# Mixture of experts behind attention: rows scattered batch by batch into a region per expert, instead of one routing of all tokens after the loop

## The chip, the cores and the metric

The kernel runs on one core of a Trainium2 chip. The number is the device time of one execution in microseconds (us). The kernel before was timed three times: 361.39 us median, 360.55 to 363.15. One more execution was recorded by the profiler; it took 361.52 us. Its recorded instructions cover a span of 359.8 us, and all times of the trace are counted from the start of that span.

Engines: PE is TensorE (matrix multiplies and transposes), DVE is VectorE, ACT is ScalarE, POOL is GpSimd, SP is SyncE, which here only issues transfers (DMAs). Each engine runs its own list of instructions in order; semaphores hold an instruction back until others are done.

## The reference

Eight batches of 256 tokens, 128 channels each. Per batch: layer norm, modulation, banded attention with 16 heads of 8 channels, a gated residual, a second layer norm; then each token goes through 2 of 8 experts.

```
x = x + ga * attention(layernorm(x) * (1 + ca) + sa)
h = layernorm(x) * (1 + cb) + sb                       # h2 in the kernel
logits = h @ gate                                      # 8 experts
w, sel = top_k(logits, 2);  w = softmax(w)
g, u = h @ experts_w1[e], h @ experts_w3[e]            # 128 -> 512
out  = sum over the token's 2 experts of w_e * ((silu(g) * u) @ experts_w2[e])
x = x + gb * out
```

The 2048 tokens make 4096 (token, expert) rows. The kernel sorts them by expert into tiles of 128 rows of one expert each. For any routing 39 tiles are enough.

## The kernel before

**Attention.** A loop over steps runs the batches as a pipeline of eight pairs `j` of heads per step. In step s, PE computes the scores of batch s for the row maxima (`scores_A`), DVE takes the maxima (`row_max`, L819), PE computes the transposed scores of batch s-1 (`scores_B`), ACT takes the exponentials (L428), POOL cuts the band out (`mask_probs`, L589), and PE weighs the values (`weigh_values`, L1183) into `psO`. SP moves q and k of a later batch into stacked form (`move_part`, L287 and L291): in step s those of batch s+3, after the scores that used the same buffer. Pieces written by their order in the code set what each engine does; there is no scheduler.

**Late stages.** Batch b is normalised and transposed in step b+2. In step b+3 it goes through `project_out` (PE), `gate_attn` (DVE, L854), `x1_sum` (POOL, L619), `ln2_stats` (DVE, L876), `ln2_rstd` (POOL, L624), `ln2_normalise` (DVE), `h2_scale` and `h2_shift` (POOL). DVE, POOL and PE have these pieces in their lists between row maxima, masks and scores. SP then stores the batch's h2 to HBM. In step b+4 the logits follow and `top2` (DVE, L897 to L919). Step 8 is the first without scores of a new batch, so the loop's last four steps only empty the pipeline.

**Routing.** After the loop all 2048 tokens are routed at once. PE sums how many rows of each expert come before each row (L1268 to L1270). DVE turns this in a chain of dependent steps (L975 to L992) into a place for each row, writes one-hot tables (L996, 32 times L1000), PE multiplies them (32 times L1277) to invert the permutation, and DVE makes of it the row lists `gat_idx` and `sca_idx` and the expert of each tile, `tile_e`.

**Drain.** 39 tiles run in a pipeline. POOL gathers the 128 rows of a tile from HBM by an indirect DMA (`gather`, L695), four tiles ahead. PE transposes them (`xs_T`, L1289), multiplies by w1 and w3 (`up`, L1297, 16 passes), DVE multiplies the halves (`gate_hidden`, L1030), PE multiplies by w2 (`down`, L1307, 8 passes), ACT copies the result (`y_copy`, L497), and POOL scatters it to HBM (`scatter`, L700). PE's list is up(n+1), xs_T(n+2), down(n). For each tile DVE copies w1 and w2, and ACT w3, of the tile's expert out of a copy of all experts in SBUF, which SP loads in steps 2 to 5. The buffers of the drain are rings of three.

**Tail.** SP loads the scattered rows back, DVE and ACT weigh the two rows of each token, POOL adds the residual, SP stores the result.

Of the kernel before, what the change touches and what calls it, by code (L numbers as in the profile page):

```python
# [25 lines left out]
P = 128  # L26
ALU = mybir.AluOpType
ACT = mybir.ActivationFunctionType
AX = mybir.AxisListType
# [28 lines left out]
def adaln_attention_moe(nc, x, wq, bq, wk, bk, wv, bv, wo, bo, gate, w1, w2, w3, c, wmod, out):  # L58
# [7 lines left out]
    TRING = 3  # L66
    ROUND = 1.5 * 2.0 ** 23
    assert L == 2 * P and C == P and NTILE % TRING == 0

    with ExitStack() as ctx:  # L70
# [8 lines left out]
        h2_d = nc.dram_tensor("h2_d", [B * L, C], F32, kind="Internal").ap()  # L79

        y_d = nc.dram_tensor("y_d", [TOPK * NTOK + NTILE * P, C], F32, kind="Internal").ap()
# [4 lines left out]
        w2_sb = sb("w2_sb", [P, E, NC, C])  # L86
# [6 lines left out]
        iota_c = sb("iota_c", [P, P], BF16)  # L93
        iota_p = sb("iota_p", [P, 1])
        iota_kt = sb("iota_kt", [P, TOPK * NT])
        dump_row = sb("dump_row", [P, NTILE])
        iotas = sb("iotas", [P, 256], I32)
# [6 lines left out]
        ntile_e = sb("ntile_e", [P, 3, E])  # L104
        upto = sb("upto", [P, 4, 2 * E])
        gat_idx = sb("gat_idx", [P, NTILE], I32)
        sca_idx = sb("sca_idx", [P, NTILE], I32)
        te_cmp = sb("te_cmp", [1, NTILE, E])
        te_sum = sb("te_sum", [1, NTILE])
        tile_e = sb("tile_e", [1, NTILE], I32)  # L110
        wts = sb("wts", [P, 4, NT])
# [47 lines left out]
        h2 = sb("h2", [P, 2, 2, C])  # L159
# [11 lines left out]
        routing = qs[:].rearrange("p r q t -> p (r q t)")  # L171
        used_routing = [0]

        def routing_buf(dt, *dims):
            n = int(np.prod(dims)) * (2 if dt == F32 else 1)
            v = routing[:, used_routing[0]:used_routing[0] + n]
            used_routing[0] += n
            v = v.bitcast(dt) if dt == F32 else v
            names = " ".join("abc"[:len(dims)])
            return v.rearrange(f"p ({names}) -> p {names}", **{k: d for k, d in zip("abc", dims)})  # L180

        place = routing_buf(F32, NT, E)
        picked = routing_buf(F32, TOPK, NT, E)
        pos = routing_buf(F32, 5, TOPK * NT)
        inv = routing_buf(F32, 5, NTILE)
        inv_rhs = routing_buf(BF16, 2, TOPK * NT, NTILE)
        inv_sel = routing_buf(BF16, TOPK * NT, NTILE)


        moe = kd[:].rearrange("p r h q t -> p (r h q t)").bitcast(F32)  # L190
        used_moe = [0]

        def moe_buf(n):
# [1162 lines left out]
```

## Time and profile before

| | |
|---|---|
| median of 3 runs | 361.39 us (360.55 to 363.15) |
| profiled execution | 361.52 us, span 359.8 us |
| attention at full rate, steps 3 to 7 | 40 to 160 us |
| step 8 and the last steps | 160 to 193 us |
| routing of all tokens | 193 to 208 us |
| first `up` of the drain | 212.7 us |
| 39 tiles, first to last copy of a result | 219.8 to 336.7 us |
| read-back, weighing, store | 337 to 359.8 us |

A row of a timeline or of the chain of waits gives the start, the duration and the line of an instruction or of several in a row. The chain of waits goes back from the last instruction to what released it, so a piece in it lies on the path that sets the end. The view by windows gives the time that each engine was busy in a stretch; an engine busy for nearly all of it sets its length.

### The profile page before, as it was taken

How to read it: one execution, taken by the hardware profiler on the slowest of the kernel's cores; microseconds unless marked ns; L12 is line 12 of the kernel's file. 1: busy time of each engine (PE TensorE's matmuls, PEld its weight loads, DVE VectorE, ACT ScalarE, POOL GpSimd, SP SyncE). 2: the span in 40 equal slices, each digit the busy share in tenths (PEclk: the TensorE clock that was granted, in tenths of full speed). 3: DMA queues.
4: the chain of work that ended last, by engine and by line, in shares of the span. 5: the costliest groups of instructions: out<-in, count | busy, mean ns of one | idle time of the engine just before them, and what ended most of it. 6: DMA issues, size and time to landing. Idle time of an engine off the chain costs nothing. (4 is left out here: it accounts for less than half of the span.)

```text
span 359.8 us, 6884 instructions
## 1 busy us (share of the span) xinstructions
PE 282.9 (79%) x2281; PEld 206.1 (57%) x2281; DVE 228.2 (63%) x573; ACT 185.5 (52%) x406; POOL 179.1 (50%) x269
## 2 busy tenths in 40 slices
PE   3578799999998999998632549999799989899300
PEld 2134355455554555554331349999799989899300
DVE  5648887888897898883468945444345445444064
ACT  7422677767676766668300144454555545455150
POOL 4120344456565656567520254666766666665321
PEclk9999999999999999999955558999999999999955
DMA  3932222737264633100000010111111111112182
GB/s 91 174 65 66 66 89 70 223 80 233 72 202 118 208 95 101 33 18 1 16 15 15 0 36 17 46 44 46 44 38 39 44 46 37 45 45 38 49 236 88
DMA packets 36243, 26.89 MB, mean 75 GB/s; under 512 B 4088, under 2 KB 31752, under 8 KB 36208
## 3 DMA queue, kind: packets, MB, share of 16 engines
q1 hardware_dynamic: 32368, 20.48, 21.0%
q0 software_dynamic: 2496, 5.12, 5.5%
q10 hardware_dynamic: 1344, 0.86, 1.3%
q8 instruction: 18, 0.29, 0.3%
q14 instruction: 17, 0.14, 0.1%
HBM read 15.41 MB, written 4.67 MB: 56 GB/s over the span
## 5 line engine op out<-in xcount | busy, mean ns | idle before, releaser
L819 DVE TENSOR_REDUCE negm<-psA 128x4 f32<-128x1024 f32 x64 | 78.2, 1223 | 14.2 <-PE psA L1141 13.2
L428 ACT ACTIVATE probs<-psB 128x512 f32<-128x512 f32 x128 | 71.1, 593 | 21.4 <-PE psB L1163 21.1
L700 POOL DMA_INDIRECT y_d<-kd,sca_idx x39 | 43.5, 1114 | 36.6 <-ACT kd L497 31.2
L589 POOL TENSOR_SCALAR_AFFINE_SELECT probs<-probs 128x512 f32<-128x512 f32 x64 | 39.1, 634 | 42.3 <-ACT probs L428 42.2
L1297 PE MATMUL psA<-kd,probs 128*128 128x128 f32 x416 | 54.6, 287 | 5.3 <-issue 3.0
L1297 PEld LDWEIGHTS psA<-kd,probs 128*128 128x128 f32 x416 | 51.0, 200 | 7.9 <-issue 4.1
L1138 PE MATMUL psA<-kd,qs 96*128 96x512 bf16 x128 | 47.5, 395 | 1.5 <-DVE negm L819 1.5
L695 POOL DMA_INDIRECT kd<-h_d,gat_idx x39 | 38.6, 989 | 18.5 <-issue 8.5
L1163 PE MATMUL psB<-qs,kd 98*128 98x256 bf16 x256 | 45.1, 273 | 1.5 <-ACT probs L428 1.0
L1307 PE MATMUL psM<-probs,kd 128*128 128x128 f32 x312 | 41.3, 275 | 0.4 <-ACT kd L497 0.4
L1030 DVE TENSOR_TENSOR kd<-psA,kd 128x512 f32<-128x512 f32 x26 | 18.0, 692 | 32.9 <-PE psA L1297 23.0
L1307 PEld LDWEIGHTS psM<-probs,kd 128*128 128x128 f32 x312 | 37.9, 192 | 0.6 <-DVE kd L1030 0.6
L1183 PE MATMUL psO<-probs,vx 128*32 128x256 f32 x512 | 37.2, 388 | 0.3 <-POOL probs L589 0.3
L501 ACT COPY probs<-w_sb 128x512 f32 x39 | 24.1, 619 | 22.9 <-issue 13.4
L1141 PE MATMUL psA<-mask_b,ident_b 128*128 128x256 bf16 x128 | 35.8, 280 | 0.0
L1163 PEld LDWEIGHTS psB<-qs,kd 98*128 98x128 bf16 x256 | 23.2, 99 | 14.9 <-ACT probs L428 4.7
L1297 PE MATMUL psB<-kd,probs 128*128 128x128 f32 x208 | 26.0, 278 | 1.7 <-issue 1.5
L1037 DVE COPY probs<-w_sb 128x512 f32 x39 | 17.2, 440 | 15.8 <-PE psM L1307 13.3
L1138 PEld LDWEIGHTS psA<-kd,qs 96*128 96x128 bf16 x128 | 12.8, 100 | 23.2 <-issue 10.4
L1297 PEld LDWEIGHTS psB<-kd,probs 128*128 128x128 f32 x208 | 24.2, 192 | 2.8 <-issue 2.1
L497 ACT COPY kd<-psM 128x128 f32<-128x128 f32 x39 | 10.3, 265 | 24.6 <-PE psM L1307 24.4
L1030 DVE TENSOR_TENSOR kd<-psB,kd 128x512 f32<-128x512 f32 x13 | 9.0, 692 | 19.4 <-PE psB L1297 13.9
(185 smaller groups left out, 405.8 us busy)
## 6 DMA issues: line engine op xcount, KB each, us to landing
w_sb<-in_L_ffn_experts_w_dram SPq DMA_DIRECT2D x12, 512.0 KB, 4.9
kd<-parts SPq DMA_DIRECT2D x96, 32.0 KB
qs<-parts SPq DMA_DIRECT2D x42, 64.0 KB
mod_sb<-mod_d SPq DMA_DIRECT2D x8, 320.0 KB, 5.3
probs<-y_d SPq DMA_DIRECT2D x8, 256.0 KB, 4.9
h_d<-h SPq DMA_DIRECT2D x8, 128.0 KB, 1.9
out_dram<-probs SPq DMA_DIRECT2D x4, 256.0 KB, 2.3
x_sb<-in_L_attn_x_dram SPq DMA_DIRECT2D x1, 640.0 KB, 10.0
```

What stands on the lines that cost most here:

```text
L428: nc.scalar.activation(probs[:, kt, n % PRING], psB[:, kt, :].rearrange("p (h q) -> p h q", h=H2), ACT.Exp).then_inc(s["exped"], 1)
L589: nc.gpsimd.affine_select(out=u, in_=u, compare_op=ALU.is_ge, fill=0.0, base=0, pattern=[[0, 2 * H2], [-sign, P]], channel_multiplier=sign ...
L695: pool.indirect_dma_start(xs[:, r], None, h2_d, bass.IndirectOffsetOnAxis(ap=gat_idx[:, n:n + 1], axis=0)).then_inc(gathered[r], 16)
L700: pool.indirect_dma_start(y_d, bass.IndirectOffsetOnAxis(ap=sca_idx[:, n:n + 1], axis=0), ys[:, r], None).then_inc(scattered[r], 16)
L819: nc.vector.tensor_reduce(negm[:, b % 2, :, :, j], psA[:, n % 2].rearrange("p q (h k) -> p q h k", h=H2), AX.X, ALU.max, negate=True).then ...
L1030: nc.vector.tensor_tensor(hid[:, r], psU[r], gate_act[:, r], ALU.mult).then_inc(s["hid_ready"], 1)
L1138: nc.tensor.matmul(psA[:, n % 2, qt, :].rearrange("p (h k) -> p h k", h=H2), qs[0:SROWS, r, j, qt * P:(qt + 1) * P], kd[0:SROWS, r, :, j, ...
L1141: last = nc.tensor.matmul(psA[:, n % 2, qt, :].rearrange("p (h k) -> p h k", h=H2)[:, :, off:off + P], ident_b[:], mask_b[:, qt], start=Fa ...
L1163: last = nc.tensor.matmul(psB[:, kt, h * L:(h + 1) * L], kd[0:SROWS + H2, r, h, j, kt * P:(kt + 1) * P], qs[0:SROWS + H2, r, j, :], start= ...
L1183: last = nc.tensor.matmul(psO[32 * g:32 * g + 32, half, :], vx[:, b % VRING, kt, j, h, :], probs[:, kt, j, h, :], start=(piece == 0), stop ...
L1297: last = nc.tensor.matmul(ps[:, k * P:(k + 1) * P], w[:, r, k * P:(k + 1) * P], xsT[:, r], start=True, stop=True)
L1307: last = nc.tensor.matmul(psY, hid[:, r, k * P:(k + 1) * P], w2_t[:, r, k * C:(k + 1) * C], start=(k == 0), stop=(k == NC - 1))
```

## The change

Routing is taken apart by batch. An expert has a region of 2176 rows in HBM (`xs_d`), written in order of arrival; seven further tiles of blank rows lie behind the regions. A row has 129 words: 128 of h2 and the number of the row of `y_d` that the expert's result goes to. Before, all rows of `xs_d` are written as blanks by 18 DMAs of SP (`fill_blanks`, 17 of 528 KB and one of 462 KB), four each in steps 0 to 3 (and the extra one), one in step 4, behind the moves of q and k that these steps issue.

- PE adds the counts of a batch behind its logits (`rank_rows`: two small matmuls), DVE makes the row numbers of it (`place_rows`: three small operations), SP copies h2 (`copy_h2`), and POOL issues four indirect DMAs a batch (`put_rows`), two for each of the two experts of a token.
- `put_rows` of batch 0 stands in step 6, of batch 1 in step 7, of batches 2, 3 and 4 in step 8, of 5, 6 and 7 in the drain. The loop ends with step 8.
- After five batches 13 full tiles exist whatever the routing is. `early_list` (DVE, step 8) names their experts and first rows; `late_list` (DVE, in the drain behind tile 7) those of the other 26.
- The drain loads a tile's rows by one direct DMA of SP (`load_xs`, ring of five), and w2 from HBM for each tile (`load_w2`); w2 is no longer copied by DVE. It has no gathers, no one-hot tables and no inverse.
- What batches 5 to 7 still lack is done in the drain at fixed tiles. `psG` and `psU` have two buffers instead of three. The exponentials of the mixing weights run on ACT at tile 13.

```diff
+            def fill_blanks(q):
+                if q == 0:
+                    sp.wait_ge(s["blank_ready"], 2)
+                    sp.dma_start(xs_d[E * CAP:XROWS].rearrange("(n p) w -> p n w", p=P), blank[:, E:]).then_inc(s["blanked"], 16)
+                sp.dma_start(xs_d[0:E * CAP].rearrange("(e q p) w -> q p e w", e=E, p=P)[q], blank[:, 0:E]).then_inc(s["blanked"], 16)
...
+            def load_w2(n):
+                if n >= TRING:
+                    sp.wait_ge(s["y_ps"], n - TRING + 1)
+                e = sp.value_load(tile_e[0:1, bass.ds(n, 1)], min_val=0, max_val=E - 1)
+                sp.dma_start(w2_t[:, n % TRING].rearrange("p (k c) -> p k c", c=C),
+                             w2[bass.ds(e, 1)].rearrange("e (k p) c -> p (e k) c", p=P)).then_inc(w2_in[n % TRING], 16)
+            def load_xs(n):
+                if n >= XRING:
+                    sp.wait_ge(scattered[(n - XRING) % TRING], 16 * ((n - XRING) // TRING + 1))
+                row = sp.value_load(tile_row[0:1, bass.ds(n, 1)], min_val=0, max_val=XROWS - P)
+                sp.dma_start(xs[:, n % XRING], xs_d[bass.ds(row, P), :]).then_inc(xs_in[n % XRING], 16)
...
-            for step in range(-AHEAD, B + 4):
+            for step in range(-AHEAD, B + 1):
...
+                if step >= 0:
+                    for q in range(4 * step, min(4 * step + 4, CAP // P)):
+                        fill_blanks(q)
...
+            for n in range(NTILE):
+                if n + TRING < NTILE:
+                    if n + TRING == NEARLY:
+                        sp.wait_ge(s["list_ready"], 4)
+                    load_w2(n + TRING)
+                if n + XRING < NTILE:
+                    if n + XRING == NEARLY:
+                        sp.wait_ge(s["list_ready"], 4)
+                        for done, count in xs_put_by(B):
+                            sp.wait_ge(done, count)
+                    load_xs(n + XRING)
...
+            def put_rows(b):
+                r = b % PAYRING
+                pool.wait_ge(s["dest_ready"], 2 * b + 2)
+                if b == 0:
+                    pool.wait_ge(s["blanked"], 16 * (CAP // P + 1))
+                for k in range(TOPK):
+                    if k == 1:
+                        pool.wait_ge(h2_copied[r], 16 * (b // PAYRING + 1))
+                    for t in range(2):
+                        pool.indirect_dma_start(xs_d, bass.IndirectOffsetOnAxis(ap=dest[:, b, k, t:t + 1], axis=0),
+                                                pay[:, r, k, t], None).then_inc(xs_put[r], 16)
...
+                    if j == 0 and 0 <= step - 6 <= B - 6:
+                        put_rows(step - 6)
+                    if j == 2 and step == B:
+                        put_rows(3)
+                    if j == 6 and step == B:
+                        put_rows(4)
...
             for n in range(NTILE):
-                if n + TRING + 1 < NTILE:
-                    pool.wait_ge(s["xsT_ps"], n + 1)
-                    gather(n + TRING + 1)
+                if n == 2:
+                    ln2_rstd(B - 1)
+                if n == 3:
+                    put_rows(B - 3)
+                if n == 6:
+                    put_rows(B - 2)
+                if n == 8:
+                    put_rows(B - 1)
                 scatter(n)
...
+            def place_rows(b):
+                dve.wait_ge(s["rank_ps"], b + 1)
...
+                nc.vector.tensor_reduce(dest[:, b], picked[:, b % 2], AX.X, ALU.max).then_inc(s["dest_ready"], 1)
...
+            def late_list():
+                dve.wait_ge(s["count_ps"], 2)
+                up_to(1, count_at(B - 1))
+                list_done(nc.vector.scalar_tensor_tensor(out=jump[:, 3], in0=upto[:, 0, E:], scalar=-float(P), in1=jump[:, 2], op0=ALU.mult, op1=ALU.add))
+                tile_list(NEARLY, NLATE, jump[:, 3])
...
+                if n == 7:
+                    place_rows(B - 1)
+                    late_list()
+                    mix_logits()
```

**POOL, step 6.** Before, from the part of q and k (L594) to the scale of h2 (L631):

```order
L594 TENSOR_TENSOR parts<-resid,parts 128x2x256
L619 TENSOR_TENSOR x_sb<-t,x_sb 128x256
L589 AFFINE_SELECT probs<-probs 128x4x128 x2
L624 TENSOR_TENSOR rs<-ve,neghalf 128x2
L589 AFFINE_SELECT probs<-probs 128x4x128 x2
L631 TENSOR_TENSOR h2m<-xn,mod_sb 128x128 x2
```

Now (`parts` is L640, `x1_sum` L665, the masks L635, `ln2_rstd` L670, `h2_scale` L677):

```order
L640 TENSOR_TENSOR parts<-resid,parts 128x2x256
L699 DMA xs_d<-pay,dest 18304x129 x4
L665 TENSOR_TENSOR x_sb<-t,x_sb 128x256
L635 AFFINE_SELECT probs<-probs 128x4x128 x2
L670 TENSOR_TENSOR rs<-ve,neghalf 128x2
L635 AFFINE_SELECT probs<-probs 128x4x128 x2
L677 TENSOR_TENSOR h2m<-xn,mod_sb 128x128 x2
```

The four DMAs of `put_rows(0)` stand ahead of `x1_sum` and of every mask of the step. Step 7 has the same with `put_rows(1)`.

**POOL, step 8.** Before, from the last masks of step 7 (pairs 6 and 7 of batch 6) to the last of step 8 (pairs 6 and 7 of batch 7):

```order
L589 AFFINE_SELECT probs<-probs 128x4x128 x2
L619 TENSOR_TENSOR x_sb<-t,x_sb 128x256
L589 AFFINE_SELECT probs<-probs 128x4x128 x2
L624 TENSOR_TENSOR rs<-ve,neghalf 128x2
L589 AFFINE_SELECT probs<-probs 128x4x128 x2
L631 TENSOR_TENSOR h2m<-xn,mod_sb 128x128 x2
L604 TENSOR_SCALAR den<-emin,npad 128x2x2x4 x2
L589 AFFINE_SELECT probs<-probs 128x4x128 x2
L639 TENSOR_TENSOR h<-h2m,mod_sb 128x128 x2
L613 TENSOR_TENSOR x_sb<-x_sb,mod_sb 128x128 x2
L589 AFFINE_SELECT probs<-probs 128x4x128 x2
```

Now (L659 is `xg`, L650 `pad_term`, L686 `h2_shift`):

```order
L635 AFFINE_SELECT probs<-probs 128x4x128 x2
L699 DMA xs_d<-pay,dest 18304x129 x4
L665 TENSOR_TENSOR x_sb<-t,x_sb 128x256
L635 AFFINE_SELECT probs<-probs 128x4x128 x2
L699 DMA xs_d<-pay,dest 18304x129 x4
L670 TENSOR_TENSOR rs<-ve,neghalf 128x2
L635 AFFINE_SELECT probs<-probs 128x4x128 x2
L677 TENSOR_TENSOR h2m<-xn,mod_sb 128x128 x2
L650 TENSOR_SCALAR den<-emin,npad 128x2x2x4 x2
L635 AFFINE_SELECT probs<-probs 128x4x128 x2
L686 TENSOR_TENSOR pay<-h2m,mod_sb 128x128 x2
L699 DMA xs_d<-pay,dest 18304x129 x4
```

Twelve DMAs now stand ahead of the last masks of batch 7, which follow behind `xg`, the next row.

**PE, the start of the drain.** Now, from the last weighing of values (L1319) on; L1343 is `project_out`, L1370 the logits, L1329 `o_T`, L1437 `xs_T`, L1445 `up`, L1335 `attn_T`, L1455 `down`:

```order
L1319 MATMUL psO<-probs,vx 32x256 x20
L1343 MATMUL psM<-wo_sb,aT 128x128 x2
L1370 MATMUL psM<-gate_sb,h2T 128x8 x2
L1329 MATMUL psO<-ident,oS 128x128 x4
L1437 MATMUL psB<-ident,qs 128x128 x2
L1445 MATMUL psA<-qs,kd 128x128 x16
L1437 MATMUL psB<-ident,qs 128x128
L1335 MATMUL psO<-ident,attn 128x128 x2
L1455 MATMUL psB<-kd,qs 128x128 x4
```

Before, between the weighing and the first `up` stood four steps of late stages, the ranks (L1268) and the 32 matmuls of the inverse (L1277). Now the late stages of batches 5 to 7 follow between the tiles, as `attn_T` does here.

## Rows read from the trace of the kernel before

**Rows 1.** Windows: stretch, us; busy us of PE, PEld, DVE, ACT, POOL; clock, DMA, GB/s.

```profile
127.00:160.00 33.00, 32.70 (x305) 18.42 (x305) 28.97 (x70) 21.61 (x47) 19.83 (x37) 1.00 0.22 55
160.00:177.00 17.00, 14.54 (x159) 7.15 (x158) 7.54 (x30) 11.45 (x24) 11.28 (x21) 1.00 0.03 10
177.00:212.40 35.40, 12.04 (x67) 8.81 (x64) 26.47 (x123) 4.39 (x9) 9.34 (x13) 0.55 0.04 11
...
219.00:337.00 118.00, 110.24 (x939) 106.15 (x937) 54.18 (x110) 61.40 (x149) 75.79 (x72) 1.00 0.16 41
```

**Rows 2.** Chain of waits, routing and first tiles: start us, duration us, what.

```profile
193.93 0.18 DVE ntile_e L975
...
201.42 4.96 PE psM L1277 x32
...
209.54 2.34 DMA kd<-h_d,gat_idx
...
212.67 6.08 PE psA L1297 x32
...
218.85 0.89 PE psM L1307 x8
```

**Rows 3.** Chain of waits, one tile in the middle of the drain.

```profile
266.67 1.79 PE psB L1297 x16
268.45 0.11 PE psO L1289
268.56 0.89 PE psM L1307 x8
269.46 0.47 issue
```

**Rows 4.** POOL in steps 6 to 8: start us, duration us of the row.

```profile
131.06 0.73 POOL L619 TENSOR_TENSOR x_sb<-t,x_sb 128x256 f32<-128x256 f32 x1 [0.44 <-DVE t L854]
...
146.87 0.73 POOL L619 TENSOR_TENSOR x_sb<-t,x_sb 128x256 f32<-128x256 f32 x1 [1.11 <-DVE t L854]
...
173.98 1.22 POOL L589 TENSOR_SCALAR_AFFINE_SELECT probs<-probs 128x512 f32<-128x512 f32 x2 [1.65 <-ACT probs L428]
```

**Rows 5.** DVE in steps 6 and 7.

```profile
133.44 0.48 DVE L876 BATCH_NORM_STATS2 stats<-x_sb 128x6 f32<-128x128 f32 x2
...
149.70 0.47 DVE L876 BATCH_NORM_STATS2 stats<-x_sb 128x6 f32<-128x128 f32 x2
```

**Rows 6.** PE behind the last mask.

```profile
175.26 1.93 PE L1183 MATMUL psO<-probs,vx 128*32 128x256 f32 x32 [0.32 <-POOL probs L589]
```

**Rows 7.** POOL, two of five gathers in a row, and DVE beside the first.

```profile
210.80 1.19 POOL L695 DMA_INDIRECT kd<-h_d,gat_idx  x1 [0.30 <-issue]
212.30 0.94 POOL L695 DMA_INDIRECT kd<-h_d,gat_idx  x1 [0.30 <-issue]
...
210.75 0.42 DVE L1038 COPY probs<-w_sb 128x512 f32 x1
```

**Rows 8.** Lines L700 and L497: duration ns min/median/max, first to last start us.

```profile
L700 POOL DMA_INDIRECT y_d<-kd,sca_idx x39: 967/1121/1207, 220.3 to 337.3; - x39
...
L497 ACT COPY kd<-psM x39: 265/265/272, 219.8 to 336.7; 128x128 f32<-128x128 f32 x39
```

**Rows 9.** ACT at the start of the drain.

```profile
212.99 1.28 ACT L491 ACT_TABLE_LOAD   x1
```

**Rows 10.** SP and ACT in steps 1 to 3.

```profile
45.50 1.06 SPq L311 DMA_DIRECT2D mod_sb<-mod_d  x2
...
64.21 0.58 SPq L287 DMA_DIRECT2D qs<-parts  x1
...
73.04 1.07 ACT L428 ACTIVATE probs<-psB 128x512 f32<-128x512 f32 x2
```

**Rows 11.** DMA issues: KB each, median us from issue to landing.

```profile
h_d<-h SPq DMA_DIRECT2D x8, 128.0 KB, 1.9
```

**Rows 12.** Page: GB/s moved in 40 slices of 9.0 us.

```profile
GB/s 91 174 65 66 66 89 70 223 80 233 72 202 118 208 95 101 33 18 1 16 15 15 0 36 17 46 44 46 44 38 39 44 46 37 45 45 38 49 236 88
```

More of the change, by code:

```diff
@@ L447, in h2T_copy @@
                 nc.scalar.copy(h2T[:], late(b)[:, 0:L]).then_inc(s["h2T_ready"], 1)
-            for step in range(-AHEAD, B + 4):
+            for step in range(-AHEAD, B + 1):
                 has = lambda b: 0 <= b < B
@@ L924, in _ @@
+            def late_list():
[3 more added lines that the diff above has]
+                tile_list(NEARLY, NLATE, jump[:, 3])
+            for step in range(-AHEAD, B + 1):
                 if step == -1:
@@ L931, in _ @@
                         x1_last(step - 3)
-                    if j == 7 and has(step - 4):
+                    if j == 7 and step < B and has(step - 4):
+                        if step - 5 >= 0:
+                            place_rows(step - 5)
+                        logits_copy(step - 4)
                         top2(step - 4)
@@ L947, in _ @@
                         half_max(step - 1, 1)
+                    if j == 0 and step == B:
+                        place_rows(3)
+                        logits_copy(4)
+                    if j == 2 and step == B:
+                        top2(4)
+                    if j == 4 and step == B:
+                        place_rows(4)
+                        early_list()
                     if j == 1 and step > -AHEAD and has(step + AHEAD + 1):
@@ L1221, in logits, with rank_alone @@
                 last.then_inc(s["lg_ps"], 1)
-            for step in range(-AHEAD, B + 4):
+                if ranked is not None:
+                    rank_rows(ranked)
+            def rank_alone(b, count=False):
+                if count:
+                    take_late(b, ("rank_read", b + 1), ("list_steps", 1))
+                else:
+                    take_late(b, ("rank_read", b + 1))
+                rank_rows(b, count)
+            for step in range(-AHEAD, B + 1):
                 if step == -1:
@@ L1234, in _ @@
                         attn_T(step - 2)
-                    if j == 7 and step > B and has(step - 4):
-                        logits(step - 4)
                     if has(a):
@@ L1242, in _ @@
                         scores_B(prev, j, 0)
-                    if j == 6 and step <= B and has(step - 4):
-                        logits(step - 4)
+                    if j == 6 and step < B and has(step - 4):
+                        logits(step - 4, step - 5 if step >= 5 else None)
+                    if j == 0 and step == B:
+                        logits(4, 3)
+                    if j == 4 and step == B:
+                        rank_alone(4, count=True)
                     if j == 2 and has(nxt):
```

548 lines of the change are left out of this document (303 added, 245 removed).

## The prediction

> **What bounds the kernel now.** I read the windows first [rows 1]. From 127 to 160 us, at full rate of the attention, PE is busy 32.70 of 33 us and DVE 28.97: PE sets the pace, DVE is close behind, and POOL has time left (19.83). From 160 to 177, in step 8, no engine is full: POOL 11.28 of 17. From 177 to 212.4 PE works only 12.04 of 35.4 us, at a clock of 0.55; this is the stretch that the change is after. From 219 to 337 PE is busy 110.24 of 118.
>
> The chain of waits [rows 2] tells what fills the third stretch: from 193.93 on a chain of DVE steps of 0.18 us each, one-hot tables until PE's inverse starts at 201.42 and takes 4.96, more DVE steps, a gather that lands 2.34 us after 209.54, and the first two `up` from 212.67, 6.08 us for 32 matmuls, about half the pace of the drain (16 in 1.79 [rows 3]). The first `down` starts at 218.85.
>
> In the drain the chain runs through PE alone: 1.79 for `up`, 0.11 for `xs_T`, 0.89 for `down`, 2.79 together, and now and then a gap of 0.47 [rows 3]. The 39 copies of results run from 219.8 to 336.7 [rows 8], so a tile takes 116.9 / 38 = 3.08 us, 0.29 more than its matmuls.
>
> The result of the sum is set against the profiled execution, 361.5 us, which is 0.1 above the median of the three runs, so it holds for the median too.
>
> **Part 1: what goes.** All of the routing and the first gather, 193.9 to 212.7, leaves the path. That is nearly 19 us, but `down(0)` comes 19 us earlier only if nothing else holds it. What comes next is POOL.
>
> **Part 2: `put_rows` in steps 6 and 7.** The price of four indirect DMAs on POOL is not in the trace; the nearest rows are the gathers, 1.19 and 0.94 us with 0.30 ahead of each [rows 7], so 5.0 to 6.0 us for four. I take 5.5. These four stand ahead of `x1_sum`, which started at 131.06 in step 6 after 0.44 of idle time, so POOL was free at 130.6 [rows 4]. Now it is free at 136.1, `x1_sum` ends at 136.9, and DVE's `ln2_stats`, which started at 133.44 [rows 5], waits until then: 3.5 us. Behind it in DVE's list stand the row maxima that PE's scores wait for. In step 7 POOL was free at 145.8 (146.87 less 1.11), so `x1_sum` ends at 152.0 instead of 147.6; `ln2_stats` started at 149.70: 2.3 us. `place_rows` adds three small DVE operations in steps 5 to 7 each, 0.65 us by 0.18 and a gap, 2 us in all; DVE's slack in rows 1 hides a part, I take 1.5. Together 7.3 us at the start of step 8. Bounds: 0, if row maxima run far enough ahead, and 10, if the masks, which also stand behind, cost PE something too.
>
> **Part 3: `put_rows` in step 8.** Three of them, 16.5 us, stand ahead of the last masks, which ended at 175.2 (173.98 and 1.22 [rows 4]). From 160 to then POOL had some 4.7 us idle (15.2 less 11.28 without the one sum that came after). If it were all filled, the last masks would come 7.3 + 16.5 - 4.7 = 19.1 us later, if none of it, 23.8. I take 20.5, nearer to the first, as the DMAs wait for little: they end at 195.7. DVE's `early_list`, some 20 dependent steps of 0.2 us, lies beside this and is hidden; without that cover it would cost 4.
>
> Then 32 matmuls of the weighing, 1.93 at full clock [rows 6] and up to twice that if the clock has fallen in a step in which PE has little to do; `project_out`, logits, `o_T`, `xs_T`, and on DVE one `gate_attn` and the first copy of w1, about 4.5 us. First `up` at 202.8, and with 6.08 us for two of them, as in rows 2, `down(0)` at 208.9 against 218.85: **9.9 us gained**. Bounds: 19 (nothing lost in steps 6 and 7, step 8 at 187) and 3 (10 lost there, no idle time filled).
>
> **Part 4: the drain.** The tiles keep 3.08 us. To this come, in tiles 0 to 14, five things. First, 19 small matmuls of late stages, at 0.11 as the transpose in rows 3 and something for waits: 2.5.
>
> Second, `put_rows` of batches 5 and 6 stand ahead of scatters 3 and 6. From a `down` to the rows of the tile five later being in SBUF I add copy 0.27 and scatter, like the gather 2.34 to landing, then SP's issue, 0.58 as a move's, with 0.4 that I allow for reading the row number, and 1.9 for the load, as the store of h2 [rows 2, 8, 10, 11]: 5.5 us. PE wants them 3 x 3.08 - 1.0 = 8.2 us after that `down`, so 2.7 are free. POOL's own free time per tile is 3.08 - 1.12 [rows 8], nearly 2, so a put of 5.5 holds a scatter by 3.6 to 4: 1.3 lost, twice: 2.6.
>
> Third, `late_list`: 18 dependent DVE operations of 0.2 and a few larger, with `place_rows` 5 us ahead of `gate_hidden(8)`. DVE has 64 of 118 us free [rows 1], 1.6 a tile, and more without the copies of w2, so some 2.3 are hidden: 2.7 lost. After it SP may fetch tile 13, with `put_rows(7)` ended: 1 more.
>
> Fourth, the exponentials at tile 13: two table loads of 1.28 [rows 9], against 1 to 1.5 of slack: 1.
>
> Fifth, more DVE work at tiles 1 to 3: 0.5.
>
> That is 10.3. As the tile has 0.29 beyond its matmuls, some of it is made up behind each stall; I take **7 lost**, with 4 and 14 as ends (all slack used; a stall at each of these places in full).
>
> What else is removed there counts nothing: 39 gathers on POOL and the copies of w2 lie beside PE. What is added there, 256 KB of w2 and 64 KB of rows a tile, lies beside it too while the DMAs are at 0.16 of their time [rows 1]. In the tail, 2 KB runs instead of 512 B in the read-back: 0 to 1, taken as 0.
>
> **Sum.** 361.5 - 9.9 + 7 = 358.6, forecast **358.5 us**.
>
> One rule weighs on this. The gather at 210.80, beside DVE's copies of weights (one of 0.42 at 210.75), took 1.19 and the one at 212.30, behind them, 0.94 [rows 7]: the copies cost a POOL DMA 0.25. The Trainium skill, "SBUF — State Buffer", "Who interferes with whom", has it harder: a DVE copy in a mode that uses both ports takes the shared pair for the whole instruction and GpSimd is blocked meanwhile. By that, a copy could cost each DMA its whole 0.42, four DMAs beside copies would be 6.6 us instead of 5.5, and the sum would come to about 361, an estimate; the rows show a bit more than half of it.
>
> **Rivals.** A: the tile gets shorter. The 0.29 us over 2.79 may come from the gathers and the copies of w2, which go. Then 38 x 0.29 = 11 us are gained, and the stalls of part 4 count in full: 361.5 - 9.9 + 10.3 - 11 = 351. For it: the chain shows gaps without a releaser. Against: the gap is on PE's side, with DVE (54 of 118) and ACT (61) far from full [rows 1].
>
> B: the puts are hidden in steps 6 to 8. PE is the bound there, not DVE; if the row maxima absorb the wait and step 8 fills its idle time, the gain is up to 19: 361.5 - 19 + 7 = 349.5. Against: DVE has only 4 us free in 33.
>
> C: the blanks hold up the moves of q and k: slower. Before batch 3's last moves SP now issues nine blanks, 4.7 MB, from about 45.5 on [rows 10], in runs of 516 B. At 236 GB/s, the most that a slice shows [rows 12], they end at 65.4, about when the last move of batch 3 was issued (64.21), and the exponentials that follow at 73.04 are safe. The point is 25 us for them, 190 GB/s. At half of 236 the moves land near 86, and steps 2 and 3 add four more blanks each behind them: 8 to 13 us lost, about 367. For it: most slices move far less, and no row shows runs of 516 B.
>
> D: sP's chain sets the tile: slower. The 5.5 us of part 4 from `down` to rows must stay under 8.2. SP puts a w2 load of 256 KB ahead of each row load, and both share its queue. If the chain takes 9 us, a tile takes (9 + 1.0) / 3 = 3.33, and 38 tiles 9.5 us more: 368. Against: 2.7 us of room.
>
> E: not what it says. If the lists came so late that 13 tiles end before the next are known, the drain would split; the list is computed at tile 7 and wanted at tile 11, so this is only a part of the ends above.
>
> **How the numbers follow.** Forecast case, 355 to 362: 0.40, of which 0.16 lies below 357.9. A 0.16, B 0.10, C 0.16, D 0.12, others 0.06. A measurement of this kernel tells about 1% from no change, 357.8 to 365.0. Faster: 0.16 + 0.16 + 0.10 = 0.42. Same: 0.24 and a little of the others, 0.27. Slower: C, D and half of the others, 0.31. The range reaches to A and B on one side and to C and D on the other and takes in the ends of parts 2 to 4 but not both worst at once: 347 to 370; for the forecast case alone 355 to 362.
>
> **What would show it.** Step by step: `ln2_stats` of batch 3 near 137 and of batch 4 some 2 us late; POOL full from 168 to 196 with twelve DMAs ahead of the last masks; first `up` at 202 to 204, at low clock; `down(0)` near 209; copies of results 3.08 apart but for stalls at tiles 3, 6, 8 and 13 that add up to 7; last copy near 334. It is wrong if a tile takes 2.8 or 3.3 in the second half of the drain (A, D), if the exponentials after 73 come late (C), or if the last masks come before 190 (B).

## The result and the profile after

The changed kernel takes 392.06 us (median of 10 runs, 389.86 to 394.14), the kernel before 361.38: 1.085 times as long, with an interval of 1.082 to 1.088. The forecast was 358.5 in a range of 347 to 370. Ratios leave out executions that lie more than 1.5% above the fastest of their kernel, medians do not. The profiled execution took 387.64 us, with a span of 385.9, 26.1 more than before; the trace explains these, and the further 4.4 us up to the median stand in no trace.

Where the time went is told by a few moments that both traces show. "Batch n" is the start of the first exponential of that batch; "last mask" is the end of POOL's last mask, "copies" are those of the results of the 39 tiles.

| us | before | after | lengthened by | forecast |
|---|---|---|---|---|
| batch 4 | 110.95 | 144.87 | 33.9 | 0 |
| batch 4 to batch 7 | 50.0 | 57.1 | 7.0 | 7.3 (part 2) |
| batch 7 to last mask | 14.2 | 25.5 | 11.3 | 13.2 (part 3) |
| last mask to first `down` | 43.7 | 13.8 | -29.9 | -30.4 (part 3) |
| first to last copy | 116.9 | 121.3 | 4.4 | 7 (part 4) |
| last copy to the end | 23.0 | 22.2 | -0.8 | 0 |

All lines but the first are near the forecast. The first alone is more than the whole loss.

The page's slices of the kernel after (PE's busy tenths, the share of the DMA engines, GB/s, 40 slices of 9.6 us):

```profile
PE   4577988825689499979897558967799999999600
...
DMA  3922399997999979532001040244335454444372
GB/s 86 180 52 71 93 168 122 163 127 212 134 122 239 131 163 201 189 92 90 31 17 36 26 133 21 81 132 121 111 105 147 123 152 138 128 139 140 89 245 82
```

From the sixth slice to the sixteenth, 48 to 154 us, the DMA engines are full (9) in nine of eleven slices, and PE falls to 2 tenths in the ninth slice and to 4 in the fourteenth. The windows after, and behind them one of the kernel before (columns as in rows 1):

```profile
40.00:127.00 87.00, 65.34 (x486) 35.49 (x485) 48.87 (x91) 43.78 (x93) 30.06 (x51) 0.82 1.02 154
...
300.00:360.00 60.00, 59.27 (x529) 58.89 (x528) 23.07 (x41) 34.62 (x84) 20.11 (x22) 1.00 0.48 138
```

```profile
80.00:100.00 20.00, 19.45 (x173) 10.82 (x171) 17.14 (x35) 14.72 (x32) 12.14 (x22) 1.00 0.50 146
```

From 40 to 127 us the DMA engines are busy for all of the stretch (1.02) and PE for 65 of 87 us, and they move only 154 GB/s. The kernel before moved nearly as much, 146, with the engines busy half of the time. From 300 to 360, in the drain, PE is busy 59.27 of 60.

The blanks, as DMA issues (KB of 1024 B each, median us from issue to landing), SP's list in steps 0 to 2 (L316 blanks, L288 moves of q; the moves of k lie between), and ACT's first exponentials of batch 4:

```profile
xs_d<-blank SPq DMA_DIRECT2D x17, 516.0 KB, 15.6
```

```profile
46.29 9.31 SPq L316 DMA_DIRECT2D xs_d<-blank  x4
...
59.47 14.27 SPq L316 DMA_DIRECT2D xs_d<-blank  x4
73.85 3.95 SPq L288 DMA_DIRECT2D qs<-parts  x1
...
88.33 0.58 SPq L288 DMA_DIRECT2D qs<-parts  x1
```

```profile
144.87 1.07 ACT L475 ACTIVATE probs<-psB 128x512 f32<-128x512 f32 x2
```

A blank DMA takes 15.6 us to land. SP cannot even issue them at its usual pace: the second four take 14.27 us to issue, where a DMA takes about 0.6. The moves of batch 3, which before began behind 45.50 and of which the last was issued at 64.21 [rows 10], begin at 73.85, and the last is issued at 88.33. (The section on the kernel says that SP moves in step s q and k of batch s+3; in the code it is batch s+1 from step 2 on, so a late move holds the very next step.) Batch 2 begins 20.1 us later than before, batch 3 27.8, batch 4 33.9. The long waits of PE for DMAs from 88 us to batch 4:

```profile
90.72 0.61 PE L1274 MATMUL psA<-kd,qs 96*128 96x512 bf16 x1 [11.40 <-DMA qs<-parts]
...
107.48 0.61 PE L1299 MATMUL psB<-qs,kd 98*128 98x256 bf16 x2 [4.65 <-DMA qs<-mT]
...
132.86 0.61 PE L1299 MATMUL psB<-qs,kd 98*128 98x256 bf16 x2 [5.06 <-DMA qs<-mT]
```

Batch 1 was 4.8 us late already; PE waits 11.40 us for the moves of batch 3, and batch 2 begins behind them. What batches 3 and 4 lose beyond that, 7.7 and 6.1 us, is for the greater part two other waits, 4.65 and 5.06 us, for `qs<-mT`: transfers of 4 KB with the row maxima, which ACT issues and which do not stand on SP's queue. The granted clock was 0.82 in the mean from 40 to 127 us, where the window before has 1.00; what part of the rest that is, no run shows.

Steps 6 and 8 after: POOL with the four DMAs of `put_rows(0)` (L699) and `x1_sum` (L665) behind them, DVE's `ln2_stats` of the same step, POOL's last masks, PE behind them (weighing, two `up`, first `down`).

```profile
164.94 1.23 POOL L699 DMA_INDIRECT xs_d<-pay,dest  x1 [0.18 <-issue]
166.47 0.96 POOL L699 DMA_INDIRECT xs_d<-pay,dest  x1 [0.30 <-issue]
...
169.01 0.96 POOL L699 DMA_INDIRECT xs_d<-pay,dest  x1 [0.30 <-issue]
169.98 0.74 POOL L665 TENSOR_TENSOR x_sb<-t,x_sb 128x256 f32<-128x256 f32 x1
```

```profile
170.76 0.49 DVE L940 BATCH_NORM_STATS2 stats<-x_sb 128x6 f32<-128x128 f32 x2 [3.10 <-issue]
```

```profile
226.25 1.22 POOL L635 TENSOR_SCALAR_AFFINE_SELECT probs<-probs 128x512 f32<-128x512 f32 x2
```

```profile
227.52 3.64 PE L1319 MATMUL psO<-probs,vx 128*32 128x256 f32 x32 [4.35 <-POOL probs L635]
...
235.27 5.44 PE L1445 MATMUL psA<-qs,kd 128*128 128x128 f32 x32 [0.44 <-ACT qs L548]
...
241.23 1.16 PE L1455 MATMUL psB<-kd,qs 128*128 128x128 f32 x8 [0.19 <-DVE qs L1134]
```

`ln2_stats` starts at 170.76, as `x1_sum` ends; before it did not wait for it [rows 4, 5]. The first `up` is at 235.27, 7.8 us behind the last mask, and the pair takes 5.44.

Copies of results in the first ten tiles and from tile 16 to 33:

```profile
L538 ACT COPY qs<-psB x10: 266/266/289, 242.4 to 281.4; 128x128 f32<-128x128 f32 x10
...
L538 ACT COPY qs<-psB x18: 266/266/267, 299.7 to 347.9; 128x128 f32<-128x128 f32 x18
```

Ten copies span 39.0 us: 4.3 a tile. Later a tile takes 2.84, with one of 3.6 among 17, and 2.79 for all others.

### The profile page after: what moved, and what is told of

Read it like the earlier page. It is cut to its first block, busy times and chain, and to the rows that moved or that the text cites. A ratio compares the mean times of both kernels' runs of the same rounds, so it can differ in the third digit from the quotient of the medians.

```text
span 385.9 us, 7270 instructions
## 1 busy us (share of the span) xinstructions
PE 292.0 (76%) x2264; PEld 209.2 (54%) x2264; DVE 211.4 (55%) x532; ACT 186.9 (48%) x407; POOL 164.8 (43%) x261
## 4 chain that ended last, share of the span: by engine, by line
PE 32%; SPq 18%; DMA 13%; issue 11%; POOL 9%; DVE 8%; ACT 4%; another core or an unknown queue 2%; ACTq 1%; DVEq 0%; POOLq 0%
PE psA L1445 12%; PE psB L1455 7%; SPq L316 6%; SPq L292 6%; DMA qs<-mT 5%; POOL xs_d L699 4%; SPq L288 3%; DMA y_d<-qs 3%; PE psO L1319 3%; DMA qs<-xs_d 2%; PE psA L1274 2%; POOL probs L635 2%; PE psB L1299 2%; DMA probs<-y_d 1%
## 5 line engine op out<-in xcount | busy, mean ns | idle before, releaser
L1445 PE MATMUL psA<-qs,kd 128*128 128x128 f32 x624 | 79.8, 283 | 5.2 <-ACT qs L548 5.2
L1445 PEld LDWEIGHTS psA<-qs,kd 128*128 128x128 f32 x624 | 76.1, 199 | 6.2 <-ACT qs L548 6.2
L758 POOL DMA_INDIRECT y_d<-qs x39 | 37.7, 967 | 71.3 <-ACT qs L538 70.7
L635 POOL TENSOR_SCALAR_AFFINE_SELECT probs<-probs 128x512 f32<-128x512 f32 x64 | 39.2, 636 | 62.0 <-ACT probs L475 62.0
L1299 PE MATMUL psB<-qs,kd 98*128 98x256 bf16 x256 | 50.2, 298 | 17.7 <-DMA qs<-mT 13.8
L1134 DVE TENSOR_TENSOR qs<-psA,kd 128x512 f32<-128x512 f32 x39 | 26.9, 690 | 51.9 <-PE psA L1445 19.1
L1319 PE MATMUL psO<-probs,vx 128*32 128x256 f32 x512 | 41.0, 423 | 8.6 <-POOL probs L635 8.6
L1455 PE MATMUL psB<-kd,qs 128*128 128x128 f32 x312 | 42.9, 281 | 4.3 <-ACT qs L538 3.2
L1455 PEld LDWEIGHTS psB<-kd,qs 128*128 128x128 f32 x312 | 38.7, 195 | 5.3 <-issue 3.0
L1277 PE MATMUL psA<-mask_b,ident_b 128*128 128x256 bf16 x128 | 38.6, 302 | 0.0
L699 POOL DMA_INDIRECT xs_d<-pay,dest x32 | 31.3, 979 | 9.1 <-issue 8.9
L544 ACT COPY kd<-w_sb 128x512 f32 x39 | 24.2, 620 | 12.1 <-issue 12.1
L532 ACT ACTIVATE kd<-psA 128x512 f32<-128x512 f32 x39 | 23.1, 593 | 9.8 <-PE psA L1445 5.1
L1319 PEld LDWEIGHTS psO<-probs,vx 128*32 128x32 f32 x512 | 12.8, 116 | 24.2 <-issue 12.3
L1144 DVE COPY kd<-w_sb 128x512 f32 x39 | 16.7, 427 | 6.3 <-issue 5.2
L1277 PEld LDWEIGHTS psA<-mask_b,ident_b 128*128 128x128 bf16 x128 | 13.8, 108 | 2.6 <-issue 0.3
## 6 DMA issues: line engine op xcount, KB each, us to landing
xs_d<-blank SPq DMA_DIRECT2D x17, 516.0 KB, 15.6
```

The lines of the kernel that those rows point to most:

```text
L635: nc.gpsimd.affine_select(out=u, in_=u, compare_op=ALU.is_ge, fill=0.0, base=0, pattern=[[0, 2 * H2], [-sign, P]], channel_multiplier=sign ...
L699: pool.indirect_dma_start(xs_d, bass.IndirectOffsetOnAxis(ap=dest[:, b, k, t:t + 1], axis=0), pay[:, r, k, t], None).then_inc(xs_put[r], 16)
L758: pool.indirect_dma_start(y_d, bass.IndirectOffsetOnAxis(ap=xs[:, n % XRING, C:W].bitcast(I32), axis=0), ys[:, r], None).then_inc(scattere ...
L1134: nc.vector.tensor_tensor(hid[:, r], psU[m % 2], gate_act[:, r], ALU.mult).then_inc(s["hid_ready"], 1)
L1277: last = nc.tensor.matmul(psA[:, n % 2, qt, :].rearrange("p (h k) -> p h k", h=H2)[:, :, off:off + P], ident_b[:], mask_b[:, qt], start=Fa ...
L1299: last = nc.tensor.matmul(psB[:, kt, h * L:(h + 1) * L], kd[0:SROWS + H2, r, h, j, kt * P:(kt + 1) * P], qs[0:SROWS + H2, r, j, :], start= ...
```

## The experiments

For each kernel the time is given with that of the kernel before on the same chip, and the moments above are read from its trace; where an interval stands, the kernel was timed several times, else the time is that of one execution. The diffs are shortened, and lines in them that are not code describe the edit. The change's own attention varies from run to run while the blanks are written: kernels that change only the drain had batch 4 at 139 to 141 us, where the profile of the change has 144.87, so differences of 5 us and more between single times of such kernels mean nothing.

**The blanks alone, in the kernel before.**

```diff
+ 18 DMAs xs_d<-blank behind broadcast_mod_rows in steps 0 to 4, as in the change
+ blank: 128 x 129 words of zeros, read again for each of the eight experts
```

> The kernel before, with nothing of the change but the 18 blank DMAs: the same runs of 516 B into a region that nobody reads, at the same places in SP's list (the source is one row of zeros per partition, read again and again). It measures the disputed price alone. Theory: the blanks make the exponentials of batch 4 begin at about 144 instead of 110.95, and the kernel takes 30 to 38 us longer, 391 to 400. Rival: part of the 34 us comes from other parts of the change in steps 0 to 5 (the copies of h2 on SP, place_rows on DVE); then less than 28 us.

403.83 us against 363.65, above the 391 to 400 expected. The blank DMAs and batch 4 there:

```profile
xs_d<-blank SPq DMA_DIRECT2D x17, 516.0 KB, 14.7
...
147.27 1.07 ACT L440 ACTIVATE probs<-psB 128x512 f32<-128x512 f32 x2
```

Batch 4 begins 36.3 us later than before. Nothing else of the change was in this kernel, so the blanks are the cause of the first line of the table, and the rival with a part for other pieces falls. (By which of the two paths a step is held differs: in this run PE waited 4.40 us for the moves of batch 4 as well, at 117.56.)

**Runs of two rows.**

```diff
+    RUN = 2
-    CAP = NTOK + P
+    CAP = NTOK + 2 * P
-  xs_d ... "(e q p) w -> q p e w"      17 DMAs, four a step
+  xs_d ... "(e q p r) w -> q p e (r w)" 9 DMAs, two a step
```

> The blanks are written in runs of two rows (1032 B) instead of one (516 B): 9,216 runs and 9 DMAs for the regions instead of 17,408 and 17, a little more bytes (9.5 MB for the regions instead of 9.0). Theory: the blanks cost the 34 us by which the exponentials of batch 4 start later (110.95 to 144.87), and each run has its price, whatever its length up to here. Then the fill takes about half as long, most of the 34 us come back and the time is 358 to 368. Rival 1: the bytes count, not the runs. Then nothing comes back, 388 to 395. Rival 2: the moves are late only because they stand behind the blanks on SP's queue; as a blank DMA is then twice as large, the same 34 us stay.

363.83 us against 362.06. Batch 4:

```profile
117.56 1.07 ACT L477 ACTIVATE probs<-psB 128x512 f32<-128x512 f32 x2
```

27.3 of the 33.9 us come back though more bytes are written, as the theory has it. The bytes are not the price. This run halves the number of DMAs too; that it is the runs shows in the DMA packets of the traces, where one of 1032 B took 56.6 ns in the mean, and one of 516 B in the change 67.9. Batch 1 to 4 keep a delay of 4 to 6.6 us.

**Rows of 576 B.**

```diff
-    W = C + 1
+    W = C + 16
```

> A row of the regions has 144 words (576 B) instead of 129 (516 B), everywhere; as many runs as in the change, 12% more bytes, but each starts on a multiple of 64 B. Theory that a run has its price whatever its length and place: the same, 388 to 398. Rival: the odd row length is what makes a run dear (62 ns a run and engine as I work it out from 516 KB in 15.6 us for four in a row, where the read-back before had about 27). Then most of the 34 us come back and the time is 358 to 368.

373.84 us against 362.06.

```profile
xs_d<-blank SPq DMA_DIRECT2D x17, 576.0 KB, 8.2
...
127.01 1.07 ACT L475 ACTIVATE probs<-psB 128x512 f32<-128x512 f32 x2
```

As many runs, and longer ones, land in 8.2 us instead of 15.6, and half of the loss comes back. Neither expectation held in full. Four DMAs of 1024 runs on 16 engines are 256 runs an engine; as four are under way at a time, a run of 516 B cost 61 ns and one of 576 B 32. The DMA packets of the two traces say the same, 67.9 ns in the mean for 516 B and 34.1 for 576 B. So these blanks of 516 B are dear by themselves, be it for the length or for the places at which such rows start, and 18,304 runs are still dear without that: batch 4 is 16 us late. It is no price of 516 B everywhere: the loads of rows in the drain, 516 B each at the same pitch, took 34.1 ns a packet (285 to 345 us).

The Trainium skill, "DMA: Bandwidth & Descriptors", "Specifications", sets the least transfer for full rate at 512 B. The blanks of 516 B are above it and went at half the rate of those of 576 B; here the measurement decides. Why, no run shows. Rows of 576 B all start at multiples of 64 B, those of 516 at multiples of 4; no kernel changed the length and the place apart.

**One gather more a tile.**

```diff
                 scatter(n)
+                if 16 <= n < 34:
+                    pool.indirect_dma_start(spare, None, xs_d, dest[:, 0, 0, 0:1])
```

> In tiles 16 to 33 POOL issues one more indirect DMA behind each scatter, a gather of 128 rows into a buffer that nobody reads. In the change these tiles take 2.79 us each, before 3.08 or more. If two indirect DMAs of POOL a tile are what made a tile longer, these 18 tiles go back to 3.1 and the time is about 5 us longer, 397. If not, tiles stay at 2.79 and the time at 392.

The gathers, and 19 copies of results from tile 16 on:

```profile
L783 POOL DMA_INDIRECT probs<-xs_d,dest x18 | 17.6, 976 | 5.5 <-issue 5.5
...
L539 ACT COPY qs<-psB x19: 265/265/286, 297.5 to 357.4; 128x128 f32<-128x128 f32 x19
```

59.9 us for 18 tiles, 3.33 a tile instead of 2.79 (3.1 expected); the kernel before had 3.08. (The time, 393.19 instead of 397, is not longer, as batch 4 came 6 us earlier in this run.)

**One DVE copy more a tile, and a POOL that is busy without a DMA.**

```diff
+                if 18 <= n < 36:
+                    nc.vector.tensor_copy(spare, w1_sb[:, bass.ds(e, 1), :])
```

```diff
                 scatter(n)
+                if 16 <= n < 34:
+                    nc.gpsimd.memset(ybuf[:, 6144:7168], 0.0)
```

> For tiles 18 to 35 DVE makes one more copy of 128x512 words, as the copy of w2 before, into a buffer that nobody reads. If this copy is what made a tile longer, these 18 tiles go back to 3.1 us and the time is about 5 us longer, 397. If the gathers were it, tiles stay at 2.79 and the time at 392.

> The change itself, and in tiles 16 to 33 POOL fills 128x1024 words behind each scatter with zeros, about 1 us, instead of the indirect gather of the earlier run (which made these tiles 3.33 us instead of 2.79). If a POOL that is busy behind its scatter is what makes a tile longer, these tiles take 3.1 to 3.4 again. If it must be an indirect DMA, they stay at 2.79.

386.67 and 383.0 us. Copies of results with the DVE copy; then the fills of POOL and copies of results with them:

```profile
L538 ACT COPY qs<-psB x19: 266/266/268, 299.6 to 349.8; 128x128 f32<-128x128 f32 x19
```

```profile
L778 POOL MEMSET probs<- 128x1024 f32 x18 | 17.4, 967 | 0.0
...
L538 ACT COPY qs<-psB x19: 266/267/268, 295.7 to 345.9; 128x128 f32<-128x128 f32 x19
```

18 tiles in 50.2 us, 2.79 each, in both. DVE's copy costs nothing, and POOL busy for 0.97 us behind its scatter costs nothing. It is the second indirect DMA, with what it moves, that makes a tile longer. The traces' records of semaphores show by what. In these tiles of the change, with the DVE copy and with the fills, every recorded update by PE came within 0.1 us behind the end of its matmul. With the added gather 13 of 40 came more than 0.3 us late, up to 1.4, and in the drain of the kernel before 46 of 104, up to 1.3.

**Blanks later.** From here on each kernel is the one ahead with one more change. First the places of the nine DMAs.

```diff
- steps 0 to 4: 2, 2, 2, 2, 1
+ steps 0 to 5: 1, 0, 2, 2, 2, 2
```

> As the run with blanks in runs of two rows, but the nine DMAs are issued one in step 0, none in step 1 and two in each of steps 2 to 5, instead of two in each of steps 0 to 3 (of which those of steps 0 and 1 lie together on SP) and one in step 4. With the runs of two rows the exponentials of batch 2 still began 6.6 us later than before (79.59 against 73.04) and kept that distance to batch 4. Theory: what is left of the blanks' price is the moves of batches 1 and 2 that wait behind the first five DMAs. Then these exponentials begin within 2 us of before and the time is 358 to 360. Rival: the DMA engines share their time between blanks and moves whenever they meet; then the 6.6 us only come later, and the time stays at 363 to 366.

368.85 us against 363.37, where 358 to 360 was expected. Batches 1 to 5 come 2.3 to 3.3 us late instead of 4 to 6.8, as the theory has it, but batch 6 comes 31.8 us behind batch 5. POOL's first put:

```profile
144.59 1.23 POOL L701 DMA_INDIRECT xs_d<-pay,dest  x1 [10.70 <-DMA xs_d<-blank]
```

It waited 10.7 us for the last blank DMA, ahead of every mask of the step. So the edit gave back more than it brought, at a place that neither the theory nor the rival had.

**Puts where POOL is idle.**

```diff
-   j == 0: put_rows(step - 6)          step 8: j == 2 put_rows(3), j == 6 put_rows(4)
+   steps 6, 7: one DMA behind j = 2, 3, 6, 7
+   step 8: one behind j = 2, 3, 4, 5, two behind j = 6, six behind the last masks
-   PAYRING = 3
+   PAYRING = 4
```

> As the spread blanks, and the indirect DMAs of put_rows are put one by one where POOL was idle: in steps 6 and 7 behind the masks or late operations of j = 2, 3, 6 and 7 (the ring of h2 has four buffers for it), in step 8 six one by one behind masks and late operations and six behind the last mask. Theory: the 8 us that the exponentials lose between batches 5 and 7 and the 11 us more to the last mask come from puts standing ahead of x1_sum and masks. Then batch 7 begins within 3 us of its distance in batch 5, the last mask comes 6 to 10 us earlier than without the move, and as six puts now stand behind it, the first copy of a result comes 8 to 13 us earlier: 347 to 353. Rival: POOL's indirect DMAs delay others wherever they stand (semaphores of PE come late while they run). Then the time falls by less than 4 us.

363.59 us against 363.37, where 347 to 353 was expected. The same wait for the blanks is in it, 7.19 us ahead of the first put; then ten copies of results:

```profile
144.85 1.23 POOL L701 DMA_INDIRECT xs_d<-pay,dest  x1 [7.19 <-DMA xs_d<-blank]
...
L540 ACT COPY qs<-psB x10: 265/265/285, 217.4 to 257.1; 128x128 f32<-128x128 f32 x10
```

From batch 5 to batch 7 it takes 40.7 us; without those 7.2 it would be 33.5, where before has 31.8 and the kernel ahead, less its 10.7, 38.7. The puts ahead of `x1_sum` and masks were worth about 5 of some 7 us; these sums take the wait to be lost in full, and a kernel further down, which has no such wait, takes 34.6. From batch 7 to the last mask it is 22.3 us instead of 25.5: 3 of 11. The first copy of a result comes 4.8 us earlier, not 8 to 13.

**Pairs in the drain.**

```diff
-   n == 3: put_rows(5); n == 6: put_rows(6); n == 8: put_rows(7)
+   two DMAs of each ahead of scatters 3, 4; 6, 7; 8, 9
```

> As the run before it in this call, and in the drain the four indirect DMAs of a batch stand in two pairs ahead of two scatters (3 and 4, 6 and 7, 8 and 9) instead of four in a row ahead of one. In the change the tiles 0 to 9 take 39.0 us where nine at 2.79 take 25.1, so 14 are lost. Theory 1: a row of four is what hurts, since the scatter behind it is held by 5 us and SP's next load with it; pairs fit into the idle time of POOL and 4 to 7 us of the 14 come back. Theory 2: each indirect DMA beside another costs 0.54 us wherever it stands, as the extra gather did; then 12 of them cost 6.5 and pairs change less than 2 us. Theory 3: the list at tile 7 and the late work on DVE make most of it, and the time stays the same.

361.33 us against 363.37. Ten copies:

```profile
L540 ACT COPY qs<-psB x10: 265/266/289, 217.2 to 255.5; 128x128 f32<-128x128 f32 x10
```

38.3 us instead of 39.7. Less than 2 us, as theory 2 has it; 1.4 us of single runs do not tell it from theory 3, which has none.

**Blanks in steps 1 to 4; exponentials at the end; blanks two a step.**

```diff
+ steps 0 to 5: 0, 1, 2, 3, 3, 0                      first kernel
+ weights_exp() and mix() behind the last tile        second, on the first
+ steps 0 to 5: 0, 2, 2, 2, 2, 1                      third, on the first
```

> As the kernel with pairs, but the nine blank DMAs are issued one in step 1, two in step 2 and three in each of steps 3 and 4, none in step 5. In the two runs before, the first put of step 6 waited for the last blank DMA, which was issued in step 5 and landed at 144: POOL stood 7 to 11 us, and the exponentials of batch 6 began 25 and 32 us after those of batch 5 instead of 16. Theory: this wait goes, as the blanks end with step 4, and the time falls by 6 to 9 us to 352 to 356; that beats the kernel before. Rival: three blank DMAs in a step hold the moves of the next one and give it back; then 359 to 363.

> As the kernel of this call with the other places of the blanks, and the exponentials of the mixing weights run behind the last tile on ACT instead of at tile 13, with the three DVE operations on them. In the change the tiles 10 to 15 held 0.8, 0.5 and 0.5 us more than 2.79 in three places, and the chain of waits goes through the two table loads there. Theory: 1 to 2 us less, as the load of the exponential's table then lies beside the wait for the last rows. Rival: the stall is somewhere else, or the table load now lies on the tail: no difference, or 1 us more.

> As the kernel that was 1.2% faster than before, with the nine blank DMAs two in each of steps 1 to 4 and one in step 5, instead of one, two, three and three in steps 1 to 4. There the three in step 4 cost: batch 4 began 21.7 us after batch 3 and batch 5 23.8 us after batch 4, before 19.6 and 18.2. Theory: two a step cost under 1 us a step, and the time falls by 3 to 5 us more, to 352 to 354. Rival: the last one, in step 5, holds the first put again, and the gain is lost: 356 to 359.

| | time | before | ratio |
|---|---|---|---|
| steps 1 to 4 | 357.18 | 361.72 | 0.988 (0.983 to 0.993) |
| exponentials at the end | 357.27 | 361.72 | 0.989 (0.982 to 0.996) |
| two a step | 358.35 | 363.65 | 0.980 (0.976 to 0.984) |

All three beat the kernel before, by 1 to 2%, and none as far as expected: 352 to 356 for the first, 1 to 2 us less than that for the second, 352 to 354 for the third, whose rival had 356 to 359. In the first, batches 0 to 3 are not late at all, and behind the three blanks of step 4 batch 5 is 6.6 us late. With the exponentials at the end the stalls of tiles 10 to 15 are gone (2.79 each), but the 38 tiles take 119.8 us in both: the gain was given back in single tiles of 3.0 to 3.8 later on. With two a step batch 5 is 3.5 late, and the first put still waits:

```profile
140.03 1.23 POOL L701 DMA_INDIRECT xs_d<-pay,dest  x1 [3.47 <-DMA xs_d<-blank]
```

3.47 us, for the last blank DMA in step 5, as the rival has it.

## Why the prediction was wrong

**The step that failed** is rival C's price, and with it the zero that the sum had for the blanks. The mechanism was named, and the trace shows it at the place named: nine blanks ahead of the moves of batch 3, and PE waiting 11.40 us for these. Three things were wrong. The rate was taken from the best slice of the kernel before, 236 GB/s [rows 12], for runs of a length that no row showed; the last of the nine blanks landed at 84.5, so their 4.7 MB went at 121 GB/s, about half of that, as the sentence on half of 236 had it. Second, at this rate C still had only 8 to 13 us. Behind the blanks SP needs 14.5 us more from the first move's issue to the last one's; the last landed at 90.67, not near 86, and batch 2 began 20.1 us late. Third, the four blanks each of steps 2 and 3 were named but added nothing: batch 3 lost 7.7 us more and batch 4 another 6.1. There PE waited not for SP's moves but for the small transfers of ACT's queue, which landed late among the blanks; no rival had this path.

With 33.9 in place of 8 to 13, C would have stood at 392.4, near the median of 392.06. In part that is chance: in the traced execution, 387.64, the other lines of the table came out some 5 us below their forecast together, and the 4.4 us by which the median lies above it are in no trace. The chance of 0.16 was too low as well: what spoke against C was only the best slice.

**Part 1 and the first half of part 3** held. The routing left the path, and from the last mask to the first `down` it is 13.8 us (13.2 forecast).

**Part 2** held: 7.0 us (7.3), and `ln2_stats` waits for the sum as said. Moving the puts brought back about 5, near the 5.8 that the sum had for them. The puts cost 0.96 us and 0.30 each, 5.0 for four, the lower end.

**The second half of part 3** held in size: 11.3 (13.2). The experiment that moved the puts shows only 3 of them to be theirs as placed; twelve DMAs must go somewhere in that step, and `early_list` on DVE, which I had as hidden, then stood ahead of `ln2_normalise` and held POOL for 2.65 us (so in the trace of the kernel with pairs).

**Part 4** came out near, 4.4 against 7, by two misses that offset each other. Rival A was right: the tile fell to 2.79 us, which is 11 us gained. The runs with an added gather and an added copy show that a second indirect DMA a tile makes it longer and DVE's copy does not, and the kernel before had late updates of PE like those beside the added gather; so it was the gathers, which went, and not the copies of w2. The stalls were 15 us, not 7 to 10.3. What I had as a scatter held up by puts is only part of it. Around tile 3, POOL (first and last put), PE (`down(3)`, `down(4)`) and ACT (the copy of result 3):

```profile
250.69 0.96 POOL L699 DMA_INDIRECT xs_d<-pay,dest  x1 [0.30 <-issue]
...
254.49 0.96 POOL L699 DMA_INDIRECT xs_d<-pay,dest  x1 [0.31 <-issue]
```

```profile
250.86 1.14 PE L1455 MATMUL psB<-kd,qs 128*128 128x128 f32 x8
...
256.91 1.13 PE L1455 MATMUL psB<-kd,qs 128*128 128x128 f32 x8 [2.79 <-ACT qs L538]
```

```profile
256.50 0.27 ACT L538 COPY qs<-psB 128x128 f32<-128x128 f32 x1 [5.53 <-remote]
```

`down(3)` is recorded at 250.86 for 1.14 us, and its result was not copied until 256.50; ACT was idle 5.53 us before it. The copy waits for a semaphore of PE and for the landing of scatter 0, which was over at 247.08. PE's update of that semaphore is recorded at 256.48, 4.48 us behind the end of `down(3)`; the next four, of matmuls that ended from 252.90 to 254.12, came within 0.26 us of it, where such an update of the next tile came 0.01 us behind its matmul. PE then waited 2.79 for ACT. The four puts, 250.69 to 255.45, lie between. At tile 6 the same is seen: updates 2.9 to 4.6 us late. Then the list:

```profile
271.02 0.19 DVE L994 TENSOR_TENSOR picked<-pick,psO 128x32 f32<-128x32 bf16 x1 [3.20 <-remote]
...
274.42 0.17 DVE L1040 SCALAR_TENSOR_TENSOR tile_row<-taken,list_sum 1x26 int32<-1x26 f32 x1
```

From the first operation of `place_rows(7)` to the last of `late_list` it is 3.6 us on DVE (5 forecast).

**Rival B** did not come: nothing was hidden in steps 6 to 8. **Rival D** did not come: with w2 and rows loaded for each tile PE is busy 59.27 of 60 us.

**The rule on ports** that was weighed (the Trainium skill, "SBUF — State Buffer", "Who interferes with whom") would have made a put dearer by DVE's copies. All 32 DMAs of the puts, minimum, median and maximum in ns:

```profile
L699 POOL DMA_INDIRECT xs_d<-pay,dest x32: 957/962/1229, 164.9 to 277.1; - x32
```

The median is near the minimum, in the drain too, where DVE copies w1 in each tile: the two puts with a whole copy of 0.43 inside them, at 254.49 and 267.27, took 0.96. The trace does not agree with a full block at these places. Some price there can be: of the scatters of the kernel before, the 31 beside such a copy took 1.19 in the median and the eight others 0.99. The first put of a row took 0.99 to 1.23 in steps 6 to 8, and 1.06 at 220.55 with DVE idle, so the 1.19 of the first gather in rows 7 need not be the copy's.

**What stays open.** Why PE's semaphores come late while POOL issues indirect DMAs one behind another: an added gather brings it, a busy POOL and an added copy don't, and the kernel before has it through its drain. Which part of the path delays them no run shows. And why a blank of 516 B costs twice one of 576, and a load of 516 B does not.

## What to carry to other kernels

A transfer that nobody waits for is not free when it stands ahead of one that somebody waits for on the same queue: cost it by bytes and by number of runs, at a rate from a row with that length of run, and where no row has it, at the worst near one, once for every step that repeats it, and ask which small transfers of other queues somebody waits for meanwhile. Rows of an odd length (a word of index behind 512 B) can be joined two by two or padded; here the first brought back 27 us of 34. Indirect DMAs of POOL in a row delayed more than POOL here: look at who waits for PE meanwhile.

## What the runs showed of the hardware

Blanks in runs of 516 B: 61 ns an engine, of 576 B: 32 ns, worked out from landings of 15.6 and 8.2 us. A DMA issue on SP, 0.6 us as a rule, took 3.6 us each (14.27 for four) while the engines were full. A second indirect DMA behind a scatter made a tile of 2.79 us one of 3.33, although POOL needed only some 2.5 us of it (0.97 and 0.98 for the two, 0.30 ahead of each). And two small transfers of ACT (4 KB each, L460), which need few bytes, took 10 us to land while the blanks were written; in the kernel before, from 57 to 138 us, these landed in 1.8 to 5.3. They stand in the chain of waits of the kernel after (start, us):

```profile
97.28 10.15 DMA qs<-mT
...
122.25 10.57 DMA qs<-mT
```

So here a full set of DMA engines delayed transfers of another queue too, not only those behind the blanks on SP's: these two are what PE waits for ahead of batches 3 and 4.
